# Down products turned round to one row per token, and the norm's scale moved into the exponent

### What is the reference?

```python
x = x + xattn0(layernorm(x), ctx)      # L0_xattn_ref
x = x + ffn0(layernorm(x))             # L0_ffn_ref
x = x + xattn1(ctx, ctx, layernorm(x), wi, mask)
x = x + ffn1(layernorm(x))

def xattn0(char, sub):
    Q, K, V = char @ Wq_c.T + bq_c, sub @ Wk_s.T + bk_s, sub @ Wv_s.T + bv_s
    char2sub = softmax(Q @ K.T / sqrt(128)) @ V
    Qs, Kc, Vc = sub @ Wq_s.T + bq_s, char @ Wk_c.T + bk_c, char @ Wv_c.T + bv_c
    sub2char = interp_linear(softmax(Qs @ Kc.T / sqrt(128)) @ Vc, L_char)
    gate = sigmoid(concat([char2sub, sub2char]) @ Wg.T + bg)
    return gate * char2sub + (1 - gate) * sub2char

def ffn0(x):            # 8 experts of 128, top 2, and a shared expert of 256
    scores = softmax(x @ gate_w.T)
    idx = top_k(scores + gate_bias, 2)
    y = sum(gate_e[:, None] * ((silu(x @ w1[e].T) * (x @ w3[e].T)) @ w2[e].T) for e in range(8))
    return y + (silu(x @ sw1.T) * (x @ sw3.T)) @ sw2.T

def xattn1(v, k, q, wi, mask):
    q, k, v = q @ wi, k @ wi, v @ wi
    scores = where(mask, q @ k.T / sqrt(128), -1e10)
    return q + softmax(scores) @ v

def ffn1(x):            # 8 experts of 176, top 2, and a shared one of 352 with a gate of its own
    w = softmax(x @ gate_w.T) * in_topk
    out = sum(w[:, e, None] * ((silu(g_e) * u_e) @ experts_down[e].T) for e in range(8))
    shared = (silu(x @ sgate.T) * (x @ sup.T)) @ sdown.T
    return out + sigmoid(x @ shared_expert_gate.T) * shared
```

### What does the change do?

It is made of these parts, and the list of steps is a new one:

- Down products have the hidden tile `hu` as the stationary side and the down weights as the moving one, so that a row of the sums is a token. They are made for each pair by itself. `add` adds the sums to x straight from PSUM; the copy to `yT` and the transpose are gone. `hu` is laid out in 64 columns a sample for this.
- In the norm ahead of the attention of layer 1 only the mean is taken away; the factor rstd goes in as the scale of the exponent, and into the query by a product in `avg`. The query is added there, and ScalarE instead of VectorE makes the copy to `onT`.
- The row of the query's bias is a product of its own (`fuse:3`), and its dot products are on VectorE (`qb`); `qk` and the transposes of the first norm go by pairs.
- The three groups of ones at the start are gone; one of two products of ones stands in the feed-forward layer 0.

```diff
-WARM = 3
...
 STEPS = """
-    warm:4 stats:0 fuse:0 warm:2 xnT:0 exp:0,0,0 warm:3 norm:0 qk kc max:0,0,1 score:0,0,1 score:0,0,0 score:0,0,2 qs
-    fuse:1 max:0,0,0 max:0,0,2 exp:0,0,1 top:0,0 exp:0,0,2 max:0,1,0 score:0,1,0 exp:0,1,0 max:0,1,1 score:0,1,1
-    score:0,1,2 max:0,1,2 turn:0,0,0 top:0,1 s2 vc turnd:0,0,2 s2exp s2mix turn:0,0,1 exp:0,1,1 turn:0,1,0 avg:0,0
-    exp:0,1,2 sum:0,0,0 rows sum:0,0,1 sum:0,0,2 p2 turnd:0,1,2 on:0,0 turn:0,1,1 s2c gate:0 c2s:0 sum:0,1,0 mix:0
-    sum:0,1,1 sum:0,1,2 stats:1,0 avg:0,1 on:0,1 xnT:1,0 norm:1,0 gate:1 c2s:1 mix:1 fuse:2 tile:0,9,0 tile:0,1,0
-    stats:1,1 tile:0,0,0 tile:0,5,0 hu:0,9,0 xnT:1,1 norm:1,1 tile:0,8,0 hu:0,1,0 hu:0,5,0 hu:0,0,0 lg:0 tile:0,6
-    hu:0,8,0 softmax:0 rank:0 tile:0,3 gates:0 tile:0,0,1 hu:0,6 tile:0,4 tile:0,2 tile:0,1,1 hu:0,3 hu:0,0,1 tile:0,7
-    hu:0,2 hu:0,1,1 gt:0 hu:0,4 hu:0,7 inner:0,1,0 innerd:0,4 innerd:0,2,0 innerd:0,5,0 innerd:0,3 innerd:0,0
-    inner:0,6 innerd:0,1,1 penalty down:0,4 innerd:0,7 down:0,8,0 down:0,9,0 down:0,1,0 down:0,3 down:0,5,0 down:0,6
-    down:0,2,0 inner:0,2,1 down:0,0 tile:0,5,1 down:0,7,0 y:0,0 tile:0,8,1 any hu:0,5,1 yT:0,0 stats:2,0 down:0,7,1
-    down:0,1,1 hu:0,8,1 down:0,2,1 innerd:0,5,1 norm:2,0 hu:0,9,1 tile:0,9,1 down:0,5,1 xnT:2,0 anyrow down:0,8,1
-    y:0,1 down:0,9,1 qw:0 yT:0,1 score:1,0,0 stats:2,1 max:1,0,0 norm:2,1 max:1,0,2 max:1,0,1 score:1,0,2 score:1,0,1
-    xnT:2,1 top:1,0 exp:1,0,1 qw:1 exp:1,0,2 max:1,1,0 score:1,1,0 max:1,1,2 score:1,1,1 max:1,1,1 exp:1,0,0
-    score:1,1,2 turn:1,0,1 top:1,1 turnd:1,0,2 turn:1,0,0 avg:1,0 sum:1,0,1 exp:1,1,0 exp:1,1,1 exp:1,1,2 sum:1,0,0
-    sum:1,0,2 turn:1,1,1 on:1,0 turnd:1,1,2 turn:1,1,0 o1:0 stats:3,0 sum:1,1,1 avg:1,1 sum:1,1,2 norm:3,0 sum:1,1,0
-    on:1,1 xnT:3,0 o1:1 tile:1,7,0 tile:1,11,0 stats:3,1 tile:1,13,0 hu:1,7,0 tile:1,2,0 xnT:3,1 norm:3,1 hu:1,11,0
-    tile:1,9,0 hu:1,13,0 lg:1 tile:1,12 hu:1,2,0 hu:1,9,0 tile:1,3 softmax:1 tile:1,6 rank:1 hu:1,12 hu:1,6 tile:1,9,1
-    hu:1,3 tile:1,5 hu:1,9,1 hu:1,5 gates:1 tile:1,11,1 hu:1,7,1 hu:1,11,1 tile:1,8 tile:1,7,1 hu:1,8 tile:1,1
-    tile:1,0 gt:1 hu:1,0 hu:1,1 tile:1,4 inner:1,6 tile:1,10 hu:1,4 innerd:1,4 hu:1,10 tile:1,13,1 inner:1,12,0
-    tile:1,2,1 innerd:1,8 hu:1,13,1 down:1,6 innerd:1,11 inner:1,1 hu:1,2,1 down:1,4 down:1,8 innerd:1,2 down:1,12,0
-    innerd:1,0 inner:1,3 innerd:1,10 down:1,11 inner:1,5 innerd:1,13 inner:1,12,1 innerd:1,7 down:1,2 down:1,1
-    inner:1,9 down:1,3 y:1,1 down:1,13 down:1,7 y:1,0 down:1,5 down:1,10 down:1,9,0 down:1,0 down:1,9,1 down:1,12,1
-    yT:1,0 yT:1,1
+    fuse:0 stats:0,0 stats:0,1 norm:0,1 norm:0,0 fuse:3 xnT:0,1 xnT:0,0 qk:0 qk:1 max:0,0,0 qb max:0,0,1 score:0,0,0
+    kc max:0,0,2 score:0,0,1 score:0,0,2 qs top:0,0 fuse:1 s2 vc exp:0,0,0 max:0,1,0 exp:0,0,2 max:0,1,2 score:0,1,0
+    score:0,1,2 exp:0,0,1 s2exp score:0,1,1 turn:0,0,0 turn:0,0,1 exp:0,1,1 turn:0,0,2 max:0,1,1 sum:0,0,0 top:0,1
+    exp:0,1,2 sum:0,0,1 s2mix avg:0,0 turnd:0,1,1 p2 exp:0,1,0 sum:0,0,2 s2c rows on:0,0 turn:0,1,2 turn:0,1,0 gate:0
+    c2s:0 sum:0,1,1 sum:0,1,0 mix:0 sum:0,1,2 on:0,1 xnT:1,0 gate:1 stats:1,0 avg:0,1 norm:1,0 c2s:1 fuse:2 tile:0,1,0
+    mix:1 tile:0,9,0 warm:1,2 stats:1,1 norm:1,1 xnT:1,1 hu:0,1,0 tile:0,5,0 hu:0,9,0 lg:0 tile:0,9,1 tile:0,0
+    tile:0,3 hu:0,5,0 softmax:0 rank:0 tile:0,6 gates:0 tile:0,7 hu:0,9,1 hu:0,0 hu:0,3 tile:0,2 gt:0 tile:0,4
+    inner:0,7 hu:0,6 inner:0,6 hu:0,7 down:0,9,0 hu:0,2 tile:0,8,0 inner:0,3 hu:0,4 tile:0,5,1 inner:0,1,0 hu:0,8,0
+    innerd:0,2,0 down:0,7,0 innerd:0,5,0 down:0,8,0 inner:0,0 hu:0,5,1 inner:0,4 down:0,2,0 down:0,5,0 inner:0,5,1
+    down:0,6,0 down:0,3,0 down:0,1,0 tile:0,8,1 tile:0,1,1 down:0,0,0 down:0,4,0 any down:0,7,1 hu:0,8,1 down:0,5,1
+    add:0,0 inner:0,2,1 down:0,8,1 down:0,4,1 down:0,3,1 stats:2,0 down:0,0,1 norm:2,0 hu:0,1,1 xnT:2,0 down:0,9,1
+    innerd:0,1,1 down:0,6,1 penalty down:0,2,1 anyrow qw:0 down:0,1,1 add:0,1 score:1,0,0 score:1,0,1 score:1,0,2
+    stats:2,1 xnT:2,1 norm:2,1 exp:1,0,1 exp:1,0,2 max:1,0,0 max:1,0,1 max:1,0,2 exp:1,0,0 top:1,0 qw:1 score:1,1,1
+    max:1,1,0 score:1,1,0 score:1,1,2 max:1,1,2 max:1,1,1 turn:1,0,1 turnd:1,0,2 turn:1,0,0 exp:1,1,1 exp:1,1,2
+    sum:1,0,1 top:1,1 avg:1,0 exp:1,1,0 sum:1,0,2 sum:1,0,0 turnd:1,1,1 on:1,0 turnd:1,1,2 turnd:1,1,0 o1:0 stats:3,0
+    sum:1,1,1 sum:1,1,2 sum:1,1,0 on:1,1 avg:1,1 norm:3,0 xnT:3,0 o1:1 stats:3,1 hu:1,2,0 norm:3,1 hu:1,7,0 tile:1,2,0
+    tile:1,11,0 tile:1,7,0 tile:1,9,0 xnT:3,1 hu:1,11,0 lg:1 hu:1,9,0 tile:1,13,1 softmax:1 rank:1 hu:1,13,1 hu:1,1
+    tile:1,1 hu:1,0 hu:1,8 tile:1,0 hu:1,13,0 tile:1,13,0 gates:1 tile:1,8 tile:1,10 tile:1,6 tile:1,3 tile:1,7,1
+    hu:1,10 hu:1,7,1 hu:1,6 gt:1 tile:1,11,1 hu:1,3 hu:1,11,1 hu:1,5 tile:1,5 hu:1,12 tile:1,12 inner:1,5 innerd:1,7
+    inner:1,3 tile:1,4 innerd:1,6 tile:1,2,1 down:1,7,0 down:1,5,0 hu:1,4 inner:1,0 hu:1,2,1 inner:1,12,0 innerd:1,13
+    innerd:1,8 down:1,7,1 inner:1,9,0 innerd:1,11 down:1,6,1 innerd:1,4 down:1,3,0 inner:1,1 down:1,8,1 down:1,0,0
+    innerd:1,2 down:1,6,0 inner:1,12,1 innerd:1,10 down:1,8,0 down:1,12,0 down:1,2,1 hu:1,9,1 down:1,13,1 down:1,11,0
+    inner:1,9,1 down:1,13,0 down:1,0,1 down:1,10,1 down:1,2,0 tile:1,9,1 add:1,0 down:1,4,0 down:1,5,1 down:1,3,1
+    down:1,10,0 add:1,1 down:1,9,0 down:1,1,0 down:1,4,1 down:1,9,1 down:1,1,1 down:1,12,1 down:1,11,1
 """
...
-        fused = sb("fused", [128, D + 3])
-        A0, qk_bias, qb_bias, qb_weight = (fused[:, a:b] for a, b in [(0, D), (D, D + 1), (D + 1, D + 2), (D + 2, D + 3)])
+        fused = sb("fused", [128, 2 * D + 2])
+        A0, qk_bias, qb_row, qb_bias = (fused[:, a:b] for a, b in [(0, D), (D, D + 1), (D + 1, 2 * D + 1),
+                                                                  (2 * D + 1, 2 * D + 2)])
...
-        hu = sb("hu", [128, max(L0_TILES, L1_TILES), PR])
+        hu = sb("hu", [128, max(L0_TILES, L1_TILES), PAIRS, PAIR])
         gate_rows = sb("gate_rows", [128, max(L0_TILES, L1_TILES), PR])
-        yT = sb("yT", [128, GT])
...
+        def tokens(tile):
+
+            return tile.rearrange("p (n q) -> p n q", q=S)
+
+        def hidden(M, t, sl):
+
+            return hu[0:M, t, sl, :].rearrange("p s (n q) -> p (s n) q", q=HALF)[:, :, 0:S]
...
-                await_copy(sp, f"yT1,{s}")
+                sp.wait_ge(y_read[s], 2)
...
-            def down_product(layer, t, *pair):
-                M, sl = tile_rows(layer, t), span(*pair)
-                b = int(pair == (1,))
-                same = DOWNS[layer][b]
-                first, last = (("down", layer, t, *pair) == same[k] for k in (0, -1))
+            def down_product(layer, t, s):
+                M = tile_rows(layer, t)
+                same = DOWNS[layer][s]
+                first, last = (("down", layer, t, s) == same[k] for k in (0, -1))
                 if first:
                     pe.wait_ge(down_in[layer], 16)
 
-                    pe.wait_ge(on_done, due("avg", layer, b))
+                    pe.wait_ge(zeroed, N_ZEROED + 1)
+                    pe.wait_ge(on_done, due("avg", layer, s))
                 if routed(layer, t):
-                    for step in gatings(layer, t, pairs_in(sl)):
+                    for step in gatings(layer, t, [s]):
                         if step[0] == "inner":
                             pe.wait_ge(gated, due(*step))
                         else:
                             await_copy(pe, fill_of(*step))
                 else:
-                    for made in parts("tile", layer, t, pairs=pairs_in(sl)):
+                    for made in parts("tile", layer, t, pairs=[s]):
                         await_copy(pe, made)
-                mm = pe.matmul(ps[:, SUM_BANKS[b], real_columns(sl)], down[layer][0:M, t, :],
-                               hu[0:M, t, real_columns(sl)], start=first, stop=last)
+                mm = pe.matmul(ps[:, SUM_BANKS[s], 0:D], hu[0:M, t, s, :], down[layer][0:M, t, :], start=first, stop=last)
                 if last:
-                    mm.then_inc(y_done[b], 1)
-
-            def keep_warm(name):
-
-                pe.wait_ge(zeroed, 2)
+                    mm.then_inc(y_done[s], 1)
+
+            def keep_warm(name, count):
+
+                pe.wait_ge(zeroed, 1)
                 await_ring(pe, name)
-                for k in range(WARM):
+                for k in range(count):
                     mm = pe.matmul(ring(name)[:, 0:128], ones[:, :], ones[:, :], start=True, stop=True)
-                    if k >= WARM - 2:
-
-                        mm.then_inc([ring_filled, emptied(name)][k - (WARM - 2)], 1)
+                    if k >= count - 2:
+
+                        mm.then_inc([ring_filled, emptied(name)][k - (count - 2)], 1)
...
                         pe.wait_ge(first_in, 16)
 
+                        mm = products_of(name, [(0, D, W["Wqc"], W["Wks"]), (D, 1, W["Wks"], W["bq_c"])])
+                    elif at == [3]:
+
+                        pe.wait_ge(first_in, 16)
```

(164 more changed lines are left out.)

17 lines of the change are left out of this document (9 added, 8 removed).

### What did one profiled run look like?

The page is one execution under the profiler, slowest core; times in us unless marked ns, Lnnn a source line. Parts: engine busy times, 40 slices in busy tenths (PEclk is TensorE's granted clock), DMA queues, the critical chain, the costliest instruction groups (busy, mean ns, idle before and its releaser), DMA issues.

```text
span 95.6 us, 1866 instructions; the slowest of 8 cores (94.2 to 95.6 us)
## 1 busy us (share of the span) xinstructions
PE 83.8 (88%) x628; PEld 67.6 (71%) x628; DVE 55.5 (58%) x208; ACT 38.5 (40%) x102; POOL 12.2 (13%) x33
## 2 busy tenths in 40 slices
PE   5399799879989788996998896999979799999990
PEld 5199525149889668995897533398968699998970
DVE  0240445358958648897965585391836789768321
ACT  3211001915934044683732107777403385463310
POOL 7020000200000202000411020000020100034900
PEclk9999999999999999999999999999999999999999
DMA  1999999999999999999700000000000000000001
GB/s 20 228 241 264 290 321 322 292 330 324 321 363 340 275 284 344 272 294 223 237 21 3 7 0 0 0 0 0 10 0 0 0 0 0 7 0 0 0 0 55
DMA packets 5352, 13.60 MB, mean 142 GB/s; under 512 B 512, under 2 KB 2816, under 8 KB 5088
## 3 DMA queue, kind: packets, MB, share of 16 engines
q1 hardware_dynamic: 5056, 12.57, 43.4%
q10 hardware_dynamic: 288, 0.92, 3.6%
HBM read 13.36 MB, written 0.13 MB: 141 GB/s over the span
## 4 chain that ended last, share of the span: by engine, by line
PE 64%; DMA 15%; DVE 7%; SPq 4%; issue 4%; POOL 2%; ACT 0%; DVEq 0%; ACTq 0%
PE ps L509 17%; DMA cols<-in_ctxT 15%; PE ps L498 12%; PE ps L466 10%; PE ps L531 9%; PE ps L480 7%; PE ps L472 5%; SPq L397 3%; PE ps L660 3%; POOL rstd L442 2%; DVE xn L797 1%; DVE stats L786 1%; DVE on L898 1%; DVE x L772 1%; DVE mv L789 1%
## 5 line engine op out<-in xcount | busy, mean ns | idle before, releaser
L509 PE MATMUL ps<-xnT,up 128*128 128x112 f32 (+2 forms) x136 | 21.9, 310 | 0.6 <-DMA up<-in_up 0.3
L509 PEld LDWEIGHTS ps<-xnT,up 128*128 128x128 f32 (+1 forms) x136 | 20.0, 189 | 1.2 <-DMA up<-in_up 0.5
L480 PE MATMUL ps<-cols,qk 128*64 128x500 f32 x48 | 11.5, 596 | 2.0 <-DMA cols<-in_ctxT 1.5
L531 PE MATMUL ps<-hu,down 128*128 128x112 f32 (+2 forms) x64 | 11.7, 318 | 0.4 <-DVE hu L1009 0.4
L498 PE MATMUL ps<-rows,pT 125*64 125x128 f32 (+1 forms) x192 | 11.6, 275 | 0.4 <-issue 0.4
L498 PEld LDWEIGHTS ps<-rows,pT 125*64 125x64 f32 (+1 forms) x192 | 10.4, 137 | 1.2 <-issue 0.9
L998 DVE SCALAR_TENSOR_TENSOR hu<-sg,ps 128x112 f32<-128x112 f32 (+2 forms) x34 | 9.7, 314 | 1.4 <-ACT sg L736 1.0
L531 PEld LDWEIGHTS ps<-hu,down 128*128 128x128 f32 (+1 forms) x64 | 9.8, 193 | 0.9 <-DVE hu L1009 0.6
L736 ACT ACTIVATE sg<-ps 128x224 f32<-128x224 f32 (+2 forms) x24 | 7.1, 319 | 7.0 <-PE ps L509 6.4
L442 POOL TENSOR_TENSOR rstd<-var,minus_half 128x1 f32<-128x1 f32 (+1 forms) x7 | 4.0, 571 | 41.2 <-DVE var L791 41.2
L480 PEld LDWEIGHTS ps<-cols,qk 128*64 128x64 f32 x48 | 3.1, 136 | 7.9 <-DMA cols<-in_ctxT 4.4
(11 more groups left out here) (139 smaller groups left out, 108.1 us busy)
## 6 DMA issues: line engine op xcount, KB each, us to landing
rows<-in_ctx SPq DMA_DIRECT2D x12, 256.0 KB, 12.8
cols<-in_ctxT SPq DMA_DIRECT2D x6, 500.0 KB, 12.1
up<-in_up SPq DMA_DIRECT2D x1, 1760.0 KB, 22.6
up<-in_up SPq DMA_DIRECT2D x1, 1280.0 KB, 15.8
down<-in_down SPq DMA_DIRECT2D x1, 896.0 KB, 23.4
second_w<-in_second_w ACTq DMA_DIRECT2D x1, 770.0 KB, 8.4
down<-in_down SPq DMA_DIRECT2D x1, 640.0 KB, 16.4
spread<-in_spread SPq DMA_DIRECT2D x1, 336.0 KB, 22.8
```

The costliest lines, as they stand in the source:

```text
L480: mm = pe.matmul(ring(name)[HALF * half:HALF * half + HALF, 0:CHUNK], qk[:, s * PAIR + HALF * half:s * PAIR + HALF * half + HALF], cols[:, ...
L509: mm = pe.matmul(ring(name)[0:M, part * n:part * n + n], up[layer][:, part, t * 128:t * 128 + M], xs, start=True, stop=True)
L531: mm = pe.matmul(ps[:, SUM_BANKS[b], real_columns(sl)], down[layer][0:M, t, :], hu[0:M, t, real_columns(sl)], start=first, stop=last)
```

### How fast was the old version?

| | before |
|---|---|
| time, median of 3 runs | 97.16 us (97.01 to 97.29) |
| time of the profiled execution | 97.39 us |
| span of the profiled execution, slowest core | 95.6 us |
| spans of the eight cores | 94.2 to 95.6 us |
| TensorE busy | 83.8 us (88%) |
| VectorE / ScalarE / GpSimd busy | 55.5 / 38.5 / 12.2 us |

### What was expected?

Loads bound the kernel until 19.6 us, then mostly TensorE. Tail -1.24, TensorE work +0.45, standing -0.8 and start +0.5 sum to -1.1 us: 96.1 us, range 94.8 to 97.7.

### Did it help?

Run time went up by 0.9%.

| | before | after |
|---|---|---|
| median time | 97.21 us (8 executions) | 98.32 us (8 executions, 97.74 to 98.91) |
| ratio to the kernel before | | 1.009, 95% interval 1.005 to 1.013 |
| time of the profiled execution | 97.39 us | 98.39 us |
| span of the slowest core | 95.6 us | 96.6 us |
| spans of the eight cores | 94.2 to 95.6 us | 93.6 to 96.6 us |

The kernel became 0.9% slower.

The account below looks back on a forecast made before the run.

Parts of the forecast that it names:

- The tail: End of the kernel: the add follows the last down product directly, without copy and transpose, so 1.24 us go.
- The down products of layer 1: Layer 1: 12 wide and 4 narrow products become 28 narrow, 5.5 us before and 6.2 us after.
- Between the layers: Between layers 0 and 1: 0.8 us less standing, two transposes of 0.45 us gone, layer 0 down products 4.2 to 4.4 us.
- The start: Kernel start: without ones the clock rises later, some early work runs slower, mostly hidden behind loads; 0.5 us charged.
- The strongest way to a slower kernel: Scores of layer 0: clock stays low, work left at 19.6 us grows 2 to 3 us; slower had chance 0.19.

Follow-up runs that it names:

- the first four experiments: Changed kernel with seven ones before the norm, 97.38 us; start ones back, 97.20 us; no ones before the norm, 100.56 us; kernel before without start ones, 98.99 us.

### Why was the prediction wrong?

A time of 96.1 us was forecast, 1.1 us less; it became 98.32 us against 97.21 us. The main cause is a fall of TensorE's granted clock to its lower level (1.2 GHz) for about 3.4 us near 40 us, on two to five of the eight cores in every execution. The new list of steps opened the standing that brings it: TensorE has two tiles' products less to do ahead of the second pair's transposes than before and two products of ones instead, and stands 1.33 us there, where it stood 0.89 us on six cores of eight and less on two. A core that falls needs 16.9 us instead of 15.4 us from there to the scores of layer 1, and one such core sets the time.

What the runs show of it, with the standings of TensorE around the second pair's norm as most cores of the profiled execution have them, and the cores with a lower mean clock. For the counts of 40, 24, 20 and 16 of 16 only cores 4 to 7 are taken, as cores 0 to 3 of that chip had a stretch at 0.81 as well.

| kernel | standing, us | cores with a lower clock |
|---|---|---|
| changed, seven ones before the norm | 0.53 + 0.21 | 0 of 40 |
| changed, four ones | 0.53 + 0.88 | 0 of 16 |
| before, profiled execution | 0.53 + 0.89 | 0 of 8 near 40 us |
| before, 28 executions beside the changed runs | not traced | 9 of 172, the place not known |
| before, no ones at the start | 0.53 + 0.89 | 0 of 24 |
| changed, one tile moved ahead | 0.53 + 0.88 + 0.35 | 28 of 48 |
| changed | 0.53 + 1.33 | 29 of 64 |
| changed, ones at the start | 0.53 + 1.33 | 3 of 20 |
| changed, no ones before the norm | 0.53 + 1.79 | 16 of 16 |

The falls near 40 us go with all the standing of the stretch together and not with the longest piece: with 0.88 us before the transposes and none behind them no core of 16 fell, with 0.35 us more behind them 28 of 48 did. How much the 0.53 us adds is not tested, as every kernel has it. The standing makes a fall likely and not certain: five of eight cores of the profiled execution after kept the clock, four of them with a standing of 1.29 to 1.33 us, and in the kernel before 9 of 172 cores (7 of them on one chip) show 0.978 to 0.982. Filling it cured the time: with seven ones the ratio to the kernel before is 0.998 (0.995 to 1.001) in place of 1.009 (1.005 to 1.013), and with three groups of three products of ones put back at the start as well 0.988 (0.984 to 0.992, three executions); each ratio is to the kernel before on the same chip, and the chips differ. The Trainium skill, page "TensorE: Matmul & The Clock Gate", Part 1, says that a monitor sets the clock by how busy the array has been recently, at half or full rate; the trace agrees, 0.50 and 1.00 being the only levels of these falls. Not settled is why with the ones at the start alone fewer cores fell, 3 of 20; in the profiled execution of that run six of eight cores stood 1.23 to 1.33 us there and one of them fell.

The steps of the prediction, one by one:

- **The tail, forecast at -1.24 us.** Right. With the copy and the transpose gone the add follows the last down product: from the end of the products that the first copy waited for to the end it was 1.61 us before (92.00 to 93.61 us), after it is 0.39 us from the last product (94.23 to 94.62 us), 1.22 us less.
- **The down products of layer 1, forecast at +0.65 us.** Undersized by 0.85 us. The 28 narrow ones (over one pair) take 6.58 us of the chain (0.235 us each, against 0.22 us put), while the chain before held only 12 wide ones (over both pairs) and 2 narrow ones, 5.08 us. The last two of the 16 ran under ScalarE's copy of the sums and cost nothing; the forecast had counted them as saved. Together +1.50 us. A standing of 0.35 us behind the last transposes came on top, so that this end of the kernel, tail included, grew by 0.50 us, where the forecast had it shrink by 0.6 us.
- **Between the layers, forecast at -0.8 us of standing, +0.2 us of down products and -0.45 us of transposes.** Right in kind and undersized: from the second pair's transposes to the scores of layer 1 a core at full clock takes 15.37 us, before 17.04 us, 1.67 us less against 1.05 us forecast, though the products of two tiles, 1.0 us, have moved from ahead of this stretch into it. TensorE is busy for 20.89 of the 22 us from 38 to 60 us, before for 19.68 us.
- **The start, forecast at +0.5 us for the missing products of ones.** Right in size, on the mean: the second pair's transposes begin at 37.6 us on the mean of eight cores, before at 37.15 us, and on the latest core at 38.5 against 37.8 us. The eight records of scores that took 1.90 us before took 3.59 us on the slowest core. The ones are worth more in the changed kernel than 0.5 us, though: put back, with nothing else, they brought these transposes from 37.9 us (the run with seven ones, same chip) to 36.6 us on the mean of four cores, and those eight records of scores took 0.58 to 0.63 us each on all eight cores.
- **The strongest way to a slower kernel, 98.3 us.** It met the time by luck and not by its cause. It had the clock low through the first scores with 2 to 3 us left over; on the slowest core those scores did run at about half speed, and the mean of the cores lost 0.45 us. What made the kernel slow was a fall 25 us later, at a place where the forecast had looked only at work gained or lost.

The step that failed is thus a missing one: the clock after the start, a term put at nothing without a reason, cost 1.5 us on each core that fell. The sum of the other terms came near on cores that kept the clock, in part by luck, as the misses had opposite signs: from stretch to stretch such a core changed by +0.45, -1.67, -0.05 and +0.50 us, together -0.8 us against -1.1 us forecast (the 35 of 64 average 93.7 us, the cores of the kernel before 95.0 us; cores that kept the clock also came to the place earlier, by 0.6 us in the profiled execution). The forecast summed work and waits for one core at full clock, took the place ahead of the second pair's transposes to be free, and did not ask what the longer standing would do to the clock, or that eight cores are eight chances.

### What carries over to other kernels?

When a new order of steps moves products away from a wait, add up TensorE's standings around it, on every core, and compare with the old order: here 0.53 and 0.88 us brought no fall on 16 cores, and 0.35 us more brought one on 28 of 48; a fall cost 1.5 us in the changed kernel. Read the spans and clocks of all cores before the chain of one; a median that went up while most cores got faster is a sign of one that falls by chance. Work that ran hidden under another engine's last step does not count as saved when it is removed.

### What did the runs show of the hardware?

- The granted clock fell not in the standing but later, with TensorE busy again: on core 7 at about 40.5 us, 2 us after TensorE had resumed at 38.48 us. Over all traced falls near 40 us it came 0.2 to 2.1 us after the start of these transposes. It was back at full 3.4 us later, and with 1.79 us of standing on three of eight cores only after 6.8 us.
- Products of ones that nothing reads were enough to keep the clock: two more of them, 0.45 us of TensorE's time that it would have stood, took the falls from 29 of 64 cores to 0 of 16.
- A third level, 0.81, held pairs of cores for a stretch of 4 to 20 us in some executions. On the chip of the first four experiments both pairs of one die had it, cores 0 and 1 from about 20.5 to 25.6 us and cores 2 and 3 from 22.1 to 30.2 us with seven ones before the norm; with one tile moved ahead it was cores 0, 1, 6 and 7 from about 81 us on, and not cores 2 to 5. The page "TensorE: Matmul & The Clock Gate" of the Trainium skill, Part 1, tells of a limit of 13/16 of the clock once three cores of a die run dense matmuls, for the whole die; 13/16 is 0.8125, and the traces agree on the level. They do not agree on the whole die, and the runs here do not show the cause.
- A clock row of nines need not be a full clock: in a stretch ahead of the first record of the clock the profile shows 1.00, while products of scores took 1.02 to 1.10 us a record there and 0.58 to 0.63 us later (the slowest core of the changed kernel, ahead of 16.6 us and behind it).
